# Copies to the diagonal of the inverse's tile by DMA instead of ScalarE, in an eight-core kernel of gated linear attention and a mixture of experts

## The chip, the cores and the metric

The kernel runs on the eight cores of one Trainium2 chip, in one launch. The metric is the time on the device in microseconds of the slowest core. A core has TensorE (PE in the profile), VectorE (DVE), ScalarE (ACT), GpSimd (POOL) and SyncE (SP), which here only issues DMAs; each runs its own list of instructions in order, and they meet at semaphores.

## The reference

One block with attention and a feed-forward part over 1024 tokens of width 256, everything in float32:

```python
h = layernorm(x) * (1 + ca) + sa
q, k, v, z = split(h @ W_qkvz)      # 16 key heads, 32 value heads of 128
b, a = split(h @ W_ba)
q, k, v = silu(causal_conv4(q, k, v))
alpha, beta = exp(-exp(A_log) * softplus(a + dt_bias)), sigmoid(b)
# each value head, token by token, with the state S (128 x 128), q and k normalized:
S = alpha_t * S
S = S + k_t outer (beta_t * (v_t - S^T k_t))
o_t = S^T q_t
x = x + ga * (rmsnorm(o * silu(z)) * norm_weight) @ W_out
x = x + gb * moe(layernorm(x) * (1 + cb) + sb)    # 16 experts, 4 chosen, 4 shared parts
```

## The kernel before

Each core computes the 128 output tokens of its own and for that goes over the 1024 tokens up to them (earlier ones are zeros), in 8 chunks of 128. The work is in 16 passes n, one for each key head with its two value heads. The recurrence is worked by chunks: within a chunk it needs the inverse of a unit lower triangular matrix of 128 x 128. A pass has 16 such units (8 chunks by 2 heads), in two halves j of 8 units.

The steps of one pass: the projections of k, v0 and v1 (`k`, `v0`, `v1`: six products each into a bank, which ScalarE copies out twice, line 846 and 847); `round` on ScalarE and `split` on GpSimd divide the next weights into `w_hi` and `w_lo` for that; the convolution taps on VectorE (`k_conv`, `v0_conv`, ...); `kk` and `triangle` (GpSimd, line 1392) form the triangular matrices `am`; `wl` (VectorE, line 1196) forms the factors of the keys.

The inverse goes through these steps: `gather` writes the 16 x 16 blocks of the diagonal to memory with eight DMAs (SyncE, line 389), `blocks_in` loads them one to a partition (`nt`), `substitute` inverts them on VectorE (lines 1232 to 1242), `blocks_out` stores them and `scatter` brings them back into `xd` with eight DMAs. VectorE turns them (`turn`), TensorE and VectorE join them to blocks of 32 rows (`y0`, `u0`), and the result of the addition `u0` (line 1262) is `xc`. `xf` copies these four blocks of 32 rows of each unit from `xc` to the diagonal of `xf`, the tile of the whole inverse: four ScalarE instructions a half, line 921. Then follow `y1`, `u1` (the blocks off the diagonal, to 64 rows), `z`, `t` (to 128 rows; `z` reads the diagonal of `xf`, line 654) and `g`, which applies the inverse to the keys.

The recurrence over the chunks is `gr` (TensorE, line 699), `st` (VectorE, 1290), `ks` (TensorE, 708) and `r` (VectorE, 1276, which writes `rr`), seven times a pass, each needing the one before.

The passes overlap: while the recurrence of pass n - 3 runs, the inverse of pass n - 2 is made and the projections of pass n. The order on each engine is written by a table of slots: a step of pass n stands at 100 n plus its slot, and each engine runs its steps sorted by that number. Slots are only an order; the semaphores decide the time. An engine that waits holds everything behind it. SyncE's order in a pass is: gather, out_weights, blocks_in, decays of the next pass (`lt`, 1 MB), weights of the one after it (`wq`, 768 KB, and three of taps), blocks_out, scatter.

Of the kernel before, what the change touches and what calls it, by code (L numbers as in the profile page):

```python
# [31 lines left out]
C = 128  # L32
# [13 lines left out]
QB = 2 * BB  # L46
# [8 lines left out]
    "gate_rows": (59,), "decays_turned": (82,), "products_turned": (100,), "k": (43, 58), "v0": (71, 71),  # L55
# [4 lines left out]
}  # L60
ACT_SLOTS = {
    "exps": (-22,), "decay": (51,), "round": (37,), "k": (50, 64), "v0": (75, 78), "k_silu": (92,),
# [5 lines left out]
}  # L68
DVE_SLOTS = {
    "gates": (-18,), "residual_gates": (78,), "softplus": (41, 46, 74), "beta": (24,), "products": (80,),  # L70
    "tables": (109,), "k_conv": (79, 81, 82), "nk": (96, 96, 98), "decays": (87, 91, 91, 93), "wl": (111,),
    "v0_conv": (100, 104, 105), "v1_conv": (133, 139, 156), "q_conv": (138, 144, 146), "kq": (153,),
    "substitute": (151, 156, 159), "turn": (191, 192), "y0": (201, 208), "u0": (209, 218), "turn_again": (216, 228),
    "st": (298, 302, 310, 319, 335, 358, 369), "r": (301, 309, 316, 332, 355, 359, 370), "o1": (389,), "o2": (389,),
    "acc": (423,),
}
POOL_SLOTS = {
    "split": (50,), "triangle": (129, 137), "roots": (159,), "scale": (392,),
}
SP_SLOTS = {  # L80
# [1377 lines left out]
```

## Time and profile before

| | |
|---|---|
| median of 3 runs | 917.15 us (914.4 to 985.53) |
| profiled execution, its own time | 916.24 us |
| its span, slowest of 8 cores (core 2) | 914.5 us (the others from 901.6) |
| mean granted TensorE clock by core | 0.913 to 0.937 |
| PE, DVE, ACT, POOL busy | 87%, 72%, 71%, 21% |
| DMA | 112082 packets, 55.35 MB |

Times in the rows are microseconds from the start of the span, unless marked ns. The view by time shows start and duration, and in brackets how long the engine had been idle and what released it. PEclk is the granted clock as a share of the full one. The clock has two levels, 1.2 and 2.4 GHz. SPq is SyncE's issue queue.

### The profile page before, as it was taken

The numbers are of one execution on the slowest core, as the hardware profiler recorded it, in microseconds if no ns is written. First come the engines' busy times: TensorE is split into PE (matmuls) and PEld (weight loads), VectorE is DVE, ScalarE is ACT, GpSimd is POOL, SyncE is SP. The second block draws the span as 40 slices with busy tenths as digits, with TensorE's granted clock in tenths as the row PEclk, the third lists the DMA queues.
The fourth block names the chain that finished last, engine by engine and source line by source line (L and its number), as shares of the span: only waits on it lengthen the run. The fifth ranks groups of instructions, "written<-read, shape, count | busy, mean of one in ns | idle before, by whom it ended". The sixth has DMA issues, their size and how long they took to land.

```text
span 914.5 us, 28625 instructions; the slowest of 8 cores (901.6 to 914.5 us)
## 1 busy us (share of the span) xinstructions
PE 799.2 (87%) x11894; PEld 704.6 (77%) x11894; DVE 654.3 (72%) x1651; ACT 650.2 (71%) x1643; POOL 191.6 (21%) x136
## 2 busy tenths in 40 slices
PE   3647789999999999999999989999999899889668
PEld 3535668788888787889787878888888788778557
DVE  4968756687878787777787878777878778541334
ACT  0425586978897989797888888888888888564031
POOL 0004120304040404031313132313141413100000
PEclk9857779999999999999999999989999999797669
DMA  6132230302122222212131313131213020002900
GB/s 162 40 57 60 58 111 8 106 13 70 51 56 63 46 75 58 62 29 90 25 95 25 95 25 94 26 94 26 93 21 99 11 75 11 24 6 70 277 7 6
DMA packets 112082, 55.35 MB, mean 61 GB/s; under 512 B 81712, under 2 KB 105648, under 8 KB 109904
## 3 DMA queue, kind: packets, MB, share of 16 engines
q1 hardware_dynamic: 111952, 53.51, 21.9%
q8 instruction: 94, 1.54, 0.7%
q14 instruction: 36, 0.29, 0.1%
HBM read 49.03 MB, written 4.46 MB: 58 GB/s over the span
## 4 chain that ended last, share of the span: by engine, by line
PE 48%; ACT 24%; DVE 18%; issue 5%; DMA 3%; SPq 1%; POOL 1%; DVEq 0%; POOLq 0%; ACTq 0%
PE bank L520 9%; PE bank L699 5%; PE bank L677 4%; PE bank L708 4%; DVE wl L1196 3%; DVE cacc L1205 3%; PE bank L530 3%; ACT cacc L847 3%; PE bank L667 3%; PE bank L663 3%; PE bank L611 3%; DVE lt L1080 3%; ACT vT L890 2%; PE bank L772 2%; ACT xf L932 2%
## 5 line engine op out<-in xcount | busy, mean ns | idle before, releaser
L1205 DVE SCALAR_TENSOR_TENSOR cacc<-xpad,cw,cacc 128x1024 f32<-128x1024 f32 x96 | 124.8, 1301 | 7.9 <-ACT cacc L847 7.3
L1392 POOL TENSOR_TENSOR am<-am,lt 128x1024 f32<-128x1024 f32 x32 | 79.5, 2486 | 190.4 <-ACT am L867 190.3
L1276 DVE SCALAR_TENSOR_TENSOR rr<-bank,tab,vp 128x128 f32<-128x128 f32 x224 | 67.8, 344 | 63.7 <-PE bank L708 63.2
L520 PE MATMUL bank<-h_hi,w_hi 128*128 128x512 f32 x192 | 73.8, 467 | 32.0 <-POOL w_lo L1384 19.0
L699 PE MATMUL bank<-rr,gk 128*128 128x128 f32 x384 | 69.1, 305 | 20.7 <-DVE rr L1276 20.7
L1290 DVE SCALAR_TENSOR_TENSOR st<-st,tab,bank 128x128 f32<-128x128 f32 x192 | 57.9, 343 | 40.8 <-PE bank L699 40.3
L867 ACT ACTIVATE am<-bank,sj 128x128 f32<-128x128 f32 x256 | 73.2, 426 | 18.9 <-DVE sj L1187 18.9
L699 PEld LDWEIGHTS bank<-rr,gk 128*128 128x128 f32 x384 | 57.3, 199 | 34.5 <-DVE rr L1276 30.1
L708 PE MATMUL bank<-st,kT 128*128 128x128 f32 x448 | 78.1, 300 | 3.5 <-DVE st L1290 3.3
L1080 DVE TENSOR_TENSOR_SCAN lt<-lt,cst 128x512 f32<-128x512 f32 x64 | 75.0, 1194 | 7.7 <-DMA lt<-decays 7.7
L913 ACT ACTIVATE km<-bank,wl 128x128 f32<-128x128 f32 x256 | 74.5, 396 | 5.4 <-PE bank L626 4.3
L1404 POOL TENSOR_SCALAR ss<-ss 128x2 f32<-128x2 f32 x16 | 12.5, 778 | 295.6 <-ACT uu L969 295.6
L708 PEld LDWEIGHTS bank<-st,kT 128*128 128x128 f32 x448 | 65.5, 200 | 11.2 <-DVE st L1290 5.2
L846 ACT ACTIVATE xpad<-bank 128x512 f32<-128x512 f32 x96 | 57.4, 598 | 21.7 <-PE bank L520 21.0
L520 PEld LDWEIGHTS bank<-h_hi,w_hi 128*128 128x128 f32 x192 | 32.6, 208 | 47.3 <-issue 18.8
L847 ACT ACTIVATE cacc<-bank,cw 128x512 f32<-128x512 f32 x96 | 66.1, 689 | 0.0
L677 PE MATMUL bank<-km,xf 128*128 128x128 f32 x512 | 65.8, 284 | 0.0
L520 PE MATMUL bank<-h_hi,w_lo 128*128 128x512 f32 x192 | 65.1, 422 | 0.0
L520 PE MATMUL bank<-h_lo,w_hi 128*128 128x512 f32 x192 | 65.0, 422 | 0.0
L677 PEld LDWEIGHTS bank<-km,xf 128*128 128x128 f32 x512 | 63.1, 201 | 0.2
L1167 DVE SCALAR_TENSOR_TENSOR cacc<-xpad,cw,cacc 128x1024 f32<-128x1024 f32 x48 | 61.5, 1281 | 2.4 <-ACT cacc L847 1.3
L900 ACT ACTIVATE vp<-bank,nk 128x256 f32<-128x256 f32 x128 | 52.1, 480 | 9.7 <-DVE rr L1276 7.7
(223 smaller groups left out, 1843.8 us busy)
## 6 DMA issues: line engine op xcount, KB each, us to landing
lt<-decays SPq DMA_DIRECT2D x16, 1024.0 KB, 5.2
wq<-in_L_attn_W_qkvz SPq DMA_DIRECT2D x16, 768.0 KB, 7.3
wo<-in_L_attn_W_out SPq DMA_DIRECT2D x16, 256.0 KB, 3.0
diagonal_blocks<-am SPq DMA_DIRECT2D x128, 16.0 KB, 1.7
nt<-diagonal_blocks SPq DMA_DIRECT2D x16, 128.0 KB, 2.5
block_inverses<-xg SPq DMA_DIRECT2D x16, 128.0 KB, 1.7
xd<-block_inverses SPq DMA_DIRECT2D x128, 16.0 KB, 2.2
am<-in_L_ffn_we SPq DMA_DIRECT2D x2, 1024.0 KB, 9.4
```

Of the source, the lines that this page charges most:

```text
L520: last = PE.matmul(b[:, :], w[:, k, col - KCOL:col - KCOL + 128], h[:, k, 512 * q:512 * (q + 1)], start=(i == 0), stop=(i == len(parts) - 1))
L677: last = PE.matmul(b[:, C * i:C * (i + 1)], xf[:, u, :], km[:, u, :], start=True, stop=True)
L699: PE.matmul(GRB[:, C * h:C * (h + 1)], gk[n % 2][:, NC * h + c, :], rr[:, h, :] if c else vp[n % 2][:, c, h, :], start=True, stop=True).th ...
L708: PE.matmul(KSB[:, C * h:C * (h + 1)], keys[:, c, :], st[:, h, :], start=True, stop=True).then_inc(ks_full.sem, 1)
L847: A(cacc[t][:, 512 * j:512 * (j + 1)], b, ACT.Copy, scale=cw[n % 2][:, tap, TAPS - 1:TAPS]).then_inc(copied.sem, 1)
L867: last = A(am[n % 2][:, NC * h + c, :], b[:, C * i:C * (i + 1)], ACT.Copy, scale=sj[:, h, c:c + 1])
L913: last = A(km[:, NC * h + c, :], b[:, C * i:C * (i + 1)], ACT.Copy, scale=wl[n % 2][:, h, c:c + 1])
L1080: V.tensor_tensor_scan(d, d, cst[:, C_ID:C_ID + 512], 0.0, ALU.mult, ALU.add).then_inc(lt_ready.sem, 1)
L1167: V.scalar_tensor_tensor(out=cacc[0][:, :], in0=xpad[0][:, j:j + T], scalar=taps[:, 0, j:j + 1], in1=cacc[0][:, :], op0=ALU.mult, op1=ALU. ...
L1205: V.scalar_tensor_tensor(out=cacc[1 + h][:, :], in0=xpad[1 + h][:, j:j + T], scalar=taps[:, 2 + h, j:j + 1], in1=cacc[1 + h][:, :], op0=AL ...
L1276: V.scalar_tensor_tensor(out=rr[:, h, :], in0=KSB[:, C * h:C * (h + 1)], scalar=tab[:, n, 0, h, c:c + 1], in1=vp[n % 2][:, c, h, :], op0=A ...
L1392: P.tensor_tensor(own, own, decay, ALU.mult).then_inc(am_ready.sem, 1)
```

## The change

The step `xf` leaves ScalarE and goes to SyncE as `place_diagonals`, with the same waits: four DMAs a half, each of 32 partitions by 8 units by 32 numbers. Each half has a semaphore of its own now, which counts 64 a pass; `z` on TensorE and `turn` of the next pass on VectorE wait on it. The five slot tables are new. In a steady pass that gives these orders:

- SyncE: xf (first half), gather of the next pass, xf (second half), blocks_in, out_weights, blocks_out, decays, weights, scatter.
- VectorE: `r` of the first chunk ahead of the first v0 tap; `wl` behind `r` of the third chunk; the third v0 tap behind `st` of the fourth; `kq` behind the last v1 tap; the last part of the substitution ahead of `r` of the sixth; both turns behind three of the scans of the decays, not one behind the first.
- TensorE: `u0` of the first half behind `v1` (first half) and a `gr`; `kq` right ahead of `t`.
- ScalarE: `round` ahead of the second v1 copy; the second `p` behind the second k copy.

```diff
--- before.py
+++ after.py
@@ -52,34 +52,34 @@
 
 SLOTS = 100
 PE_SLOTS = {
-    "gate_rows": (59,), "decays_turned": (82,), "products_turned": (100,), "k": (43, 58), "v0": (71, 71),
-    "nk": (94,), "kk": (101, 117), "v1": (122, 136), "qz": (141,), "kq": (148,), "vt": (175, 176, 183, 194),
-    "y0": (203, 204), "kt": (216, 233), "u0": (220, 225), "y1": (227, 239), "u1": (238, 244), "z": (247, 265),
-    "t": (264, 284), "g": (274, 285, 285, 292), "xo": (302,), "gr": (301, 314, 323, 335, 340, 359, 372),
-    "ks": (307, 318, 329, 338, 344, 368, 375), "qs": (382,), "ux": (378,), "pu": (385,), "ot": (409,), "wo": (418,),
+    "gate_rows": (53,), "decays_turned": (73,), "products_turned": (76,), "k": (42, 59), "v0": (67, 70),
+    "nk": (97,), "kk": (102, 119), "v1": (123, 136), "qz": (142,), "kq": (161,), "vt": (175, 176, 182, 187),
+    "y0": (204, 209), "kt": (215, 232), "u0": (224, 226), "y1": (226, 239), "u1": (240, 243), "z": (249, 265),
+    "t": (264, 283), "g": (274, 287, 289, 292), "xo": (303,), "gr": (301, 319, 324, 336, 341, 360, 373),
+    "ks": (307, 320, 329, 338, 344, 367, 375), "qs": (380,), "ux": (380,), "pu": (387,), "ot": (413,), "wo": (420,),
 }
 ACT_SLOTS = {
-    "exps": (-22,), "decay": (51,), "round": (37,), "k": (50, 64), "v0": (75, 78), "k_silu": (92,),
-    "k_square": (93,), "kk": (115, 117, 117, 125), "v1": (137, 137), "qz": (147,), "q_silu": (149,),
-    "v0_silu": (156,), "q_square": (150,), "v1_silu": (160,), "vt": (184, 186, 187, 194),
-    "kt": (216, 220, 233, 249), "xf": (229, 254), "y1": (232, 246), "p": (245, 256), "z": (253, 269),
-    "t": (262, 288), "g": (283, 294, 297, 308), "xo": (308,), "u": (387,), "o1": (392,), "squares": (394,),
-    "o3": (404,), "ogt": (411,),
+    "exps": (-24,), "decay": (78,), "round": (33,), "k": (51, 52), "v0": (69, 80), "k_silu": (90,),
+    "k_square": (93,), "kk": (115, 117, 121, 125), "v1": (131, 140), "qz": (144,), "q_silu": (150,),
+    "v0_silu": (161,), "q_square": (150,), "v1_silu": (166,), "vt": (184, 184, 186, 195),
+    "kt": (216, 220, 230, 242), "y1": (226, 244), "p": (249, 258), "z": (252, 277), "t": (260, 289),
+    "g": (283, 294, 297, 300), "xo": (306,), "u": (389,), "o1": (392,), "squares": (395,), "o3": (402,),
+    "ogt": (416,),
 }
 DVE_SLOTS = {
-    "gates": (-18,), "residual_gates": (78,), "softplus": (41, 46, 74), "beta": (24,), "products": (80,),
-    "tables": (109,), "k_conv": (79, 81, 82), "nk": (96, 96, 98), "decays": (87, 91, 91, 93), "wl": (111,),
-    "v0_conv": (100, 104, 105), "v1_conv": (133, 139, 156), "q_conv": (138, 144, 146), "kq": (153,),
-    "substitute": (151, 156, 159), "turn": (191, 192), "y0": (201, 208), "u0": (209, 218), "turn_again": (216, 228),
-    "st": (298, 302, 310, 319, 335, 358, 369), "r": (301, 309, 316, 332, 355, 359, 370), "o1": (389,), "o2": (389,),
-    "acc": (423,),
+    "gates": (-24,), "residual_gates": (49,), "softplus": (-6, 2, 28), "beta": (-14,), "products": (77,),
+    "tables": (110,), "k_conv": (79, 80, 83), "nk": (98, 98, 98), "decays": (84, 89, 90, 95), "wl": (115,),
+    "v0_conv": (100, 103, 120), "v1_conv": (136, 145, 158), "q_conv": (147, 150, 150), "kq": (159,),
+    "substitute": (150, 155, 160), "turn": (191, 195), "y0": (203, 208), "u0": (209, 218), "turn_again": (211, 223),
+    "st": (298, 302, 310, 319, 335, 358, 369), "r": (299, 307, 312, 328, 351, 363, 374), "o1": (389,), "o2": (389,),
+    "acc": (435,),
 }
 POOL_SLOTS = {
-    "split": (50,), "triangle": (129, 137), "roots": (159,), "scale": (392,),
+    "split": (53,), "triangle": (115, 133), "roots": (185,), "scale": (410,),
 }
 SP_SLOTS = {
-    "weights": (-59,), "decays": (33,), "gather": (116,), "blocks_in": (123,), "out_weights": (120,),
-    "blocks_out": (152,), "scatter": (155,),
+    "weights": (-52,), "decays": (35,), "gather": (122,), "blocks_in": (125,), "out_weights": (128,),
+    "blocks_out": (130,), "scatter": (159,), "xf": (221, 223),
 }
 
 
@@ -244,8 +244,8 @@
         base = counted("substitution_steps", 2 * (BB - 1))
         inverses_stored, xd_in = counted("inverses_in_dram", 16), counted("inverses_placed", 16 * NB)
         turned = counted("blocks_turned", 2)
-        yc_ready, xc_added, xt_turned, xf_copied = (counted(w, 2) for w in (
-            "level0_product", "level0_added", "level0_turned", "level0_copied"))
+        yc_ready, xc_added, xt_turned = (counted(w, 2) for w in ("level0_product", "level0_added", "level0_turned"))
+        xf_copied = [counted(f"diagonals_placed{g}", 16 * C // QB) for g in range(2)]
         y1_done, p_done = counted("level1_product", 2), counted("level1_added", 2)
         z_done, t_done, g_done, xo_done = (counted("last_product", 2), counted("last_added", 2), counted("g_copied", 4),
                                            counted("own_inverse_turned", 1))
@@ -415,6 +415,15 @@
                     sp.dma_start(xd[BB * b:BB * (b + 1), :, at:at + BB],
                                  d_inverses[n % 2, :, b].rearrange("u i t -> i u t")).then_inc(xd_in.sem, 16)
 
+            def place_diagonals(n, j):
+
+                xc_added.need(sp, n, j + 1)
+                full["g"].need(sp, n - 1, 4)
+                full["xo"].need(sp, n - 1, 1)
+                for p in range(0, C, QB):
+                    sp.dma_start(xf[p:p + QB, UG * j:UG * (j + 1), p:p + QB],
+                                 xc[p:p + QB, UG * j:UG * (j + 1), :]).then_inc(xf_copied[j].sem, 16)
+
             weights(0)
             weights(1)
 
@@ -429,10 +438,11 @@
             sp.wait_ge(flag("decays_in_dram"), 16)
 
             steps_of = {"weights": weights, "decays": decays, "gather": gather, "blocks_in": load_blocks,
-                        "out_weights": out_weights, "blocks_out": store_inverses, "scatter": scatter}
+                        "out_weights": out_weights, "blocks_out": store_inverses, "scatter": scatter,
+                        "xf": place_diagonals}
             for n, name, j in order(SP_SLOTS):
                 if name != "weights" or n >= 2:
-                    steps_of[name](n)
+                    steps_of[name](*((n, j) if name == "xf" else (n,)))
 
 
             e1, e3 = (w.rearrange("e (k p) h -> p e k h", p=128) for w in (we1, we3))
@@ -648,7 +658,7 @@
 
                     b = fill(n, name, j)
                     p_done.need(pe, n, j + 1)
-                    xf_copied.need(pe, n, j + 1)
+                    xf_copied[j].need(pe, n, xf_copied[j].per)
                     for i in range(UG):
                         u = UG * j + i
                         last = PE.matmul(b[HB:C, HB * i:HB * (i + 1)], a[0:HB, u, HB:C], xf[0:HB, u, 0:HB],
@@ -912,14 +922,6 @@
                         c = 4 * q + i
                         last = A(km[:, NC * h + c, :], b[:, C * i:C * (i + 1)], ACT.Copy, scale=wl[n % 2][:, h, c:c + 1])
                     last.then_inc(km_done.sem, 1)
-                elif name == "xf":
-
-                    xc_added.need(act, n, j + 1)
-                    full["g"].need(act, n - 1, 4)
-                    full["xo"].need(act, n - 1, 1)
-                    for p in range(0, C, QB):
-                        last = A(xf[p:p + QB, group(j), p:p + QB], xc[p:p + QB, group(j), :], ACT.Copy)
-                    last.then_inc(xf_copied.sem, 1)
                 elif name == "y1":
                     b = filled(n, name, j)
                     for p in (QB, HB + QB):
@@ -1244,7 +1246,7 @@
                 elif name == "turn":
 
                     xd_in.need(dve, n, xd_in.per)
-                    xf_copied.need(dve, n - 1, j + 1)
+                    xf_copied[j].need(dve, n - 1, xf_copied[j].per)
                     full["y1"].need(dve, n - 1, j + 1)
                     V.transpose(xc[:, group(j), :], xd[:, group(j), :]).then_inc(turned.sem, 1)
                 elif name == "y0":
```

## Rows read from the trace of the kernel before

**Rows 1.** The page, part 1: busy us, share of the span, instructions.

```profile
PE 799.2 (87%) x11894; PEld 704.6 (77%) x11894; DVE 654.3 (72%) x1651; ACT 650.2 (71%) x1643; POOL 191.6 (21%) x136
```

**Rows 2.** Busy time by window: us, each engine's busy us, PEclk, DMA share, GB/s.

```profile
535.23:581.18 45.95, 43.48 (x735) 38.69 (x731) 37.40 (x95) 39.38 (x101) 11.97 (x9) 1.00 0.22 59
581.18:629.63 48.45, 46.46 (x735) 41.32 (x730) 37.34 (x94) 39.44 (x101) 11.96 (x9) 0.93 0.21 57
```

**Rows 3.** Waits of TensorE, 160:780, then 780:914: total us, times, longest.

```profile
PE bank L699 <- DVE rr L1276: 14.9, 25, 0.9
PE bank L520 <- ACT cacc L847: 7.4, 23, 0.4
PE bank L520 <- POOL w_lo L1384: 7.3, 13, 1.2
...
PE bank L530 <- ACT km L913: 3.0, 2, 1.6
```

**Rows 4.** `wl` by its line (min/median/max ns), then instructions by time, 439:488.

```profile
L1196 DVE TENSOR_TENSOR wl<-sj,lt x16: 180/2358/2367, 76.2 to 769.4; 128x16 f32<-128x16 f32 x16
...
441.63 2.35 POOL L1392 TENSOR_TENSOR am<-am,lt 128x1024 f32<-128x1024 f32 x1 [0.48 <-ACT am L867]
443.94 0.59 DVE L1276 SCALAR_TENSOR_TENSOR rr<-bank,tab,vp 128x128 f32<-128x128 f32 x2
...
444.33 0.75 PE L699 MATMUL bank<-rr,gk 128*128 128x128 f32 x4 [0.83 <-DVE rr L1276]
```

**Rows 5.** The copies by their line: duration ns min/median/max.

```profile
L921 ACT ACTIVATE xf<-xc x128: 398/413/419, 113.3 to 826.8; 32x256 f32<-32x256 f32 x128
```

**Rows 6.** SyncE's issues by time, 439:488, then its own waits, 300:700.

```profile
444.01 3.75 SPq L389 DMA_DIRECT2D diagonal_blocks<-am  x8
450.98 0.34 SPq L396 DMA_DIRECT2D nt<-diagonal_blocks  x1
...
457.23 0.38 SPq L363 DMA_DIRECT2D wq<-in_L_attn_W_qkvz  x1
...
465.00 0.33 SPq L403 DMA_DIRECT2D block_inverses<-xg  x1
467.19 3.77 SPq L415 DMA_DIRECT2D xd<-block_inverses  x8
...
SPq L396 <- DMA diagonal_blocks<-am: 10.4, 9, 2.7
```

**Rows 7.** DMA issues, 400:500: KB each, median us to landing.

```profile
lt<-decays SPq DMA_DIRECT2D x2, 1024.0 KB, 5.8
wq<-in_L_attn_W_qkvz SPq DMA_DIRECT2D x2, 768.0 KB, 8.1
...
nt<-diagonal_blocks SPq DMA_DIRECT2D x3, 128.0 KB, 2.3
...
xd<-block_inverses SPq DMA_DIRECT2D x16, 16.0 KB, 2.2
```

**Rows 8.** Instructions of VectorE and one of TensorE by time, 439:488.

```profile
439.67 0.41 DVE L1262 TENSOR_TENSOR xc<-bank,xc 128x256 f32<-128x256 f32 x1
...
453.92 0.29 DVE L1232 TENSOR_SCALAR xg<-nt 128x256 f32<-128x256 f32 x1
...
459.86 1.14 PE L654 MATMUL bank<-xf,am 64*64 64x64 f32 x16
...
471.32 1.22 DVE L1080 TENSOR_TENSOR_SCAN lt<-lt,cst 128x512 f32<-128x512 f32 x1
...
473.72 0.45 DVE L1249 STREAM_TRANSPOSE xc<-xd 128x256 f32<-128x256 f32 x1 [0.22 <-DMA xd<-block_inverses]
```

**Rows 9.** The first pass: SyncE's issue, the chain of waits, VectorE by time.

```profile
86.94 0.38 SPq L363 DMA_DIRECT2D wq<-in_L_attn_W_qkvz  x1
...
92.32 4.99 DMA block_inverses<-xg
...
102.63 0.45 DVE L1249 STREAM_TRANSPOSE xc<-xd 128x256 f32<-128x256 f32 x1 [5.37 <-DMA xd<-block_inverses]
```

## The prediction

> **What bounds the kernel now.** The page comes first: TensorE is busy 87% of the span, VectorE and ScalarE a little over 70% each [rows 1]. That average mixes a filling head, a draining tail and a steady stretch from about 160 to 780 us, in which one head pair follows another every 46 to 48 us. So the next view is busy time by window, one period each [rows 2]: in a clean period of 45.95 us TensorE works 43.48 and ScalarE 39.38; another is 2.5 us longer, and in it the mean granted clock is 0.93. TensorE is the bound, and what an edit off TensorE can give is only the roughly 2.4 us per period in which TensorE stands still. The view of waits says what ends them [rows 3]: in 620 us (13.3 periods) 14.9 us wait for the correction `rr` of VectorE, 7.4 for ScalarE's copy of a projection and 7.3 for GpSimd's `w_lo`, together 29.6 us.
>
> The order of instructions, with VectorE, GpSimd and TensorE side by side, shows the largest of them [rows 4]. `wl`, a product of 16 columns, took 180 ns at its fastest and 2358 ns in the median: it starts when GpSimd's second triangle product starts (441.63) and lets go when that ends (443.98). `r` stands behind it, starts at 443.94, and TensorE stands still for 0.83 us until it is there. `wl` is cheap by itself; what it costs is the length of that triangle product, and an order that puts it behind `r` moves the cost without shortening `wl`.
>
> **Removed.** Eight ScalarE copies of 413 ns a period [rows 5], 3.3 us. ScalarE isn't the bound, so they count only where TensorE waits for ScalarE. The first four stand ahead of `round`, from which GpSimd makes `w_lo`; taking out 1.65 us, and moving `round` ahead of v1's second copy, covers that wait (7.3 us in 13, so 0.56 each). The second four stand between the k and v0 copies, where 23 waits of at most 0.4 us are; 1.65 us cover these too. Both gains, 7.3 and 7.4 us, are upper ends; the lower end is nothing, if ScalarE only reaches another wait.
>
> **Reordered.** `wl` goes behind `r` of the third chunk, so the 0.83 us disappear; `r` of the first chunk goes ahead of the first v0 tap, which removes the shorter wait of about 0.3. Together that is the 14.9 us. What is late next at these places is TensorE itself. So the known gain lies between 0 and 29.6 us; as the cause of the largest part is seen directly, I take all of it and charge what is new separately.
>
> **Added on SyncE's queue.** Eight DMAs a period, each of 256 pieces of 128 bytes (32 KB). The nearest rows are the eight gathers of 256 pieces: 3.75 us for the eight issues, so 0.47 each; a scatter of as many pieces into SBUF lands in 2.2 us [rows 6, 7]. So 3.75 us of SyncE, and some 2.2 us of latency in place of 1.65 us of ScalarE (between 0.5, its issue alone, and 5.0, the longest landing of a small transfer [rows 9]). The first half can leave after the addition at 439.67 [rows 8], while the gather behind it starts only at 444.01: up to 3.9 us of cover for 1.9 us of issues, though TensorE's product for that addition now stands behind one projection and one chunk, which may eat all of it. The second half leaves behind the gather, at about 447.8, is issued by 449.7 and lands by 451.9; its reader starts at 459.86 [rows 8]. So the copy itself is hidden with some 8 us to spare, and still with 5 at the upper end. The Trainium skill, "DMA: Bandwidth & Descriptors", section "Anatomy of one DMA — SWDGE (gpsimd) path", speaks against the change: about 2.0 us fixed per DMA on that path, plus bytes over 436 GB/s, which gives an estimate of 2.1 us for each, and were four of them one behind the other, 8.3 us a half. The rows show eight issues inside 3.75 us, so the fixed part overlaps; even 8.3 us would end shortly before that reader and add nothing to the sum.
>
> What the eight issues can cost is lateness of what stands behind them. Between gather and `blocks_in` come 1.9 us of issues, in a stretch in which SyncE waits 2.7 us for the gathers anyway [rows 6]. The block load lands 2.3 us after 450.98, at 453.3, and the substitution starts at 453.92 [rows 6 to 8]: cover 0.6 us. If the first half delays the gather by 1.9 and the second the load by 1.9, that is 3.8 - 0.6 = 3.2 us a period; lower end 0.
>
> `blocks_out` now goes ahead of decays and weights, and so these, and the scatter, go behind the end of the substitution at 465.0. Before, the weights went at 457.23, the decays just ahead of them, and both were out of the way of the scatter at 467.19 [rows 6]. The head shows what happens when they are not: a store issued 5.4 us behind the weights (86.94) took 4.99 us to land, so the queue ran empty 10.4 us after their issue [rows 9]. In the middle of the run the weights land in 8.1 us [rows 7]. With weights at 465.8 the queue is empty at 473.9 to 476.2, and `xd` lands 2.2 later, 476.1 to 478.4. VectorE needed it at 473.72 [rows 8]; but the turns now stand behind two more scans (1.22 us [rows 8]) and one `r` of 0.6 [rows 4]: 476.8. New wait 0 to 1.7 us. The decays land 5.8 us [rows 7] after 465.4, at 471.2, against a scan that started at 471.3: nothing, with no cover left.
>
> So new waits lie between 0 and 3.2 + 1.7 = 4.9 us a period. I take 0.75: near the low end, as the load's cover is a wait that is there anyway, and about the middle for `xd`. 13.3 x 0.75 = 10 us.
>
> **Head and tail.** In the first pass VectorE waits 5.4 us for `xd` because the inverses were stored behind the weights [rows 9]; now they are stored first, but the scatter follows the weights, and three scans run ahead of it. I take -3 us, between 0 and -5. In the tail TensorE waits 3.0 us in two places for ScalarE's `km` copies [rows 3], behind the removed copies; -2, between 0 and -3.
>
> **Sum**, against the profiled execution, 916.2 us (914.5 of span), which is 0.9 under the median of the runs: 916.2 - 29.6 + 10 - 5 = 891.6. New waits of 0.3 to 1.3 a period give 885 to 899.
>
> **The rivals.**
> 1. No new wait at all: 916.2 - 29.6 - 5 = 882. For it: covers of 2.7 and 8 us where the copies' issues and landings fall. Against: VectorE runs without slack before the turns: at 473.72 it had to wait 0.22 us already [rows 8].
> 2. The scatter waits for the weights in full, 1.7 us a period: 882 + 23 = 905. For it: the head's row. Against: the shorter landing in the middle.
> 3. The block load comes late in full, 3.2 us: 882 + 43 = 925. For it: the small cover of 0.6. Against: the wait of 2.7 us in which the issues fall.
> 4. TensorE, packed more closely, falls more often to the lower level of its clock (half of 2.4 GHz). The longer period shows what that costs, 2.5 us at a mean of 0.93 [rows 2]. Half of that in every period, on top of the forecast: 892 + 17 = 909. For it: kq now stands right ahead of t and z, all small products, and one row shows such a period. Against: the clean one has a clock of 1.00 while TensorE is busy 95% of it.
> 5. The slower side: SyncE's order becomes the bound. Gather behind the first half, block load behind the second, then substitution, and behind its end now decays, weights and scatter: 3.2 and 1.7 add up, 4.9 us a period, and 882 + 65 = 947. It turns from gain to loss once the new waits pass 2.6 us a period (29.6 + 5 over 13.3). For it: each step waits for the one before. Against: it needs both upper bounds at once.
> That the change doesn't do what it says isn't likely: the copies leave ScalarE whatever else happens.
>
> **How the numbers follow.** Forecast 0.38, rivals in order 0.18, 0.12, 0.12, 0.08, 0.12. The likeliest case gives 892. The range of 8 in 10 goes from 876 (rival 1 with its own spread) to 925 (rival 3), and leaves out the slower case. A measurement of this kernel can tell about 2% from no change: 898.8 and 935.5 on the median of 917.15. Faster holds rival 1, nearly all of the forecast and the edge of 2 and 4: 0.54; slower 0.12; within 0.34.
>
> **What would show it.** Per period: `rr` waits on TensorE gone, `wl` still about 2.3 us or less but with no one behind it, no wait for `w_lo`, ScalarE 3.3 us less busy, period 44.5 us or so. On VectorE, waits ahead of the substitution (block load), the scans (decays) and the turns (`xd`) are the new costs; each over 1 us a period would prove me wrong in that term. If TensorE waited at z for the DMA copies, the cover of 8 us was misread. A clock well under 0.99 in the steady stretch would be rival 4.

## The result, and the profile after

The changed kernel is slower: 956.23 us median of four runs (952.55 to 960.83) against 927.28 of four of the kernel before (914.4 to 985.53), ratio 1.0444, 95% interval 1.0348 to 1.054. Forecast were 892 us and a range of 876 to 925. The profiled execution took 958.95 us (span 957.2; before 914.5). Ratios and intervals here leave out executions in which one die of the chip was disturbed (of the kernel before, 914.4 and 917.15 us are left), and two experiments below have no ratio, as only one execution of each is left.

First the page of the changed kernel, parts 1 and 4 (busy time; the chain that ended last). The same 11894 matmul instructions keep TensorE busy 42.7 us longer than in [rows 1], as much as the whole span grew; ScalarE has lost its copies; the chain runs 17% of the span through SyncE's queue.

```profile
PE 841.9 (88%) x11894; PEld 749.7 (78%) x11894; DVE 632.2 (66%) x1651; ACT 603.5 (63%) x1515; POOL 183.2 (19%) x136
...
PE 59%; SPq 17%; DVE 10%; DMA 7%; issue 4%; ACT 3%; POOL 1%; POOLq 0%; DVEq 0%; ACTq 0%
```

Next, where the time lies. The block load is issued once a pass; its line gives the first and the last issue. Before, then after:

```profile
L396 SPq DMA_DIRECT2D nt<-diagonal_blocks x16: 337/337/338, 81.1 to 778.3; - x16
```

```profile
L396 SPq DMA_DIRECT2D nt<-diagonal_blocks x16: 337/598/1900, 75.9 to 830.7; - x16
```

The fifteen passes between take 697.2 / 15 = 46.48 us each before and 754.8 / 15 = 50.32 after: +57.6 us in all. Up to the first load it is 5.2 us shorter, behind the last one 9.7 us shorter (136.2 to 126.5). 57.6 - 5.2 - 9.7 = 42.7: the whole difference of the spans. So head and tail gained and the steady stretch lost. Busy time in it, before and after (columns as in [rows 2]):

```profile
160.00:780.00 620.00, 583.99 (x9633) 518.97 (x9631) 491.58 (x1228) 523.67 (x1335) 159.54 (x106) 0.99 0.21 57
```

```profile
160.00:800.00 640.00, 605.16 (x8901) 543.22 (x8895) 440.20 (x1167) 453.93 (x1139) 142.00 (x99) 0.87 0.25 59
```

Before, that is 13.34 passes with 43.8 us of TensorE's work and 2.70 us of idling each; after, 12.72 passes with 47.6 and 2.74. The whole fifteen passes, before and after:

```profile
81.10:778.30 697.20, 649.25 (x10570) 573.75 (x10569) 542.32 (x1346) 575.68 (x1458) 172.34 (x113) 0.96 0.21 58
```

```profile
75.90:830.70 754.80, 700.55 (x10629) 625.61 (x10628) 523.26 (x1353) 535.72 (x1350) 165.59 (x113) 0.87 0.24 59
```

That is 43.3 us of work and 3.2 of idling a pass, then 46.7 and 3.6. Of the 57.6 us, 51.3 are work and 6.3 idling. **TensorE idles little longer than before; it works slower**, at a mean granted clock of 0.87 for 0.99 in the steady stretch. The core shown is the slowest one, and its clock is the lowest: on the mean of the eight cores a pass grew by 3.34 us, 2.66 of work and 0.67 of idling. Why, two views of waits (160:800) and one of order tell together. TensorE's waits first; against [rows 3], the ones for ScalarE's `cacc` and GpSimd's `w_lo` are gone, and `rr` has 11 long ones for 25 short:

```profile
PE bank L709 <- DVE rr L1278: 29.7, 11, 4.2
```

VectorE's waits in the same stretch have a new one, for the block load `nt`: 35.6 / 12.72 = 2.8 us a pass. There is none for `xd` and none for the decays.

```profile
DVE xg L1234 <- DMA nt<-diagonal_blocks: 35.6, 12, 4.5
```

And one pass by time, all engines (start, duration, engine and line), to be read against [rows 4, 6, 8]:

```profile
445.54 6.95 SPq L415 DMA_DIRECT2D xd<-block_inverses  x8
...
467.84 0.42 DVE L1264 TENSOR_TENSOR xc<-bank,xc 128x256 f32<-128x256 f32 x1 [1.81 <-PE bank L540]
468.12 2.36 POOL L1394 TENSOR_TENSOR am<-am,lt 128x1024 f32<-128x1024 f32 x1 [0.64 <-ACT am L877]
468.29 3.56 SPq L424 DMA_DIRECT2D xf<-xc  x4
471.94 5.27 SPq L389 DMA_DIRECT2D diagonal_blocks<-am  x8
477.26 2.57 SPq L424 DMA_DIRECT2D xf<-xc  x4
479.87 0.60 SPq L396 DMA_DIRECT2D nt<-diagonal_blocks  x1
...
482.37 0.29 DVE L1234 TENSOR_SCALAR xg<-nt 128x256 f32<-128x256 f32 x1 [3.31 <-DMA nt<-diagonal_blocks]
484.93 0.95 PE L709 MATMUL bank<-rr,gk 128*128 128x128 f32 x4 [3.02 <-DVE rr L1278]
...
490.13 1.96 PE L664 MATMUL bank<-xf,am 64*64 64x64 f32 x16
```

The triangle product ends at 470.48. The gather could start then, but the first four copies hold SyncE until 471.85; it starts 1.5 us late, takes 5.27 us for 3.75, and the next four copies take 2.57. SyncE finds all gathers landed (its wait of up to 2.7 us in [rows 6] is gone), yet issues the load 9.4 us after the triangle's end; before it was 7.0. The substitution starts 11.9 us after the triangle for 9.9, and VectorE, which has no other work left, comes to it 1.4 us sooner than before: 2.0 + 1.4 is the wait of 3.3. Behind the substitution's first steps on VectorE stands `rr`, and TensorE stops for 3.02 us.

These are single passes, and that of [rows 6] has the longest of SyncE's waits for the gathers. In the mean of the 14 passes before and 13 after whose triangle product ends between 150 and 780 us, the load is issued 6.0 us behind that end before and 9.1 after. The gather starts 1.1 us later, its issues take 5.1 us for 4.0, and 2.9 us for 2.0 pass from its end to the load; the substitution starts 12.2 us behind the triangle for 9.9.

What follows the stop is in windows of 4 us of the same pass: the clock falls to half behind it and stays there, though TensorE is then busy without a gap; it is at the full level again only in the last window. The product at z shows it: 1.96 us here, 1.14 before [rows 8].

```profile
476.00:480.00 4.00, 4.00 (x73) 3.28 (x72) 2.96 (x5) 3.34 (x11) 0.00 (x0) 1.00 0.25 34
480.00:484.00 4.00, 1.90 (x12) 1.22 (x10) 1.34 (x8) 3.55 (x8) 0.00 (x0) 1.00 0.43 110
484.00:488.00 4.00, 3.07 (x23) 3.06 (x24) 3.69 (x16) 0.70 (x2) 0.00 (x0) 0.67 0.03 6
488.00:492.00 4.00, 4.00 (x36) 3.56 (x34) 3.59 (x16) 1.74 (x3) 2.16 (x2) 0.50 0.00 0
492.00:496.00 4.00, 4.00 (x13) 3.37 (x13) 0.61 (x2) 1.01 (x2) 0.00 (x0) 0.55 0.41 113
496.00:500.00 4.00, 4.00 (x33) 3.77 (x33) 1.63 (x5) 3.62 (x7) 0.00 (x0) 1.00 0.98 298
```

Last, prices by line: duration of an issue, min/median/max in ns, then `wl`, which is no longer caught behind the triangle product [rows 4].

```profile
L389 SPq DMA_DIRECT2D diagonal_blocks<-am x128: 311/449/1991, 70.8 to 827.6; - x128
...
L424 SPq DMA_DIRECT2D xf<-xc x128: 591/610/1752, 105.9 to 869.7; - x128
...
L1198 DVE TENSOR_TENSOR wl<-sj,lt x16: 174/178/2255, 68.6 to 821.5; 128x16 f32<-128x16 f32 x16
```

### The profile page after: what moved, and what is told of

Same layout as the page of the kernel before. It is cut to its first block, busy times and chain, and to the rows that moved or that the text cites. A ratio compares the mean times of both kernels' runs of the same rounds, so it can differ in the third digit from the quotient of the medians.

```text
span 957.2 us, 28625 instructions; the slowest of 8 cores (927.7 to 957.2 us)
## 1 busy us (share of the span) xinstructions
PE 841.9 (88%) x11894; PEld 749.7 (78%) x11894; DVE 632.2 (66%) x1651; ACT 603.5 (63%) x1515; POOL 183.2 (19%) x136
## 4 chain that ended last, share of the span: by engine, by line
PE 59%; SPq 17%; DVE 10%; DMA 7%; issue 4%; ACT 3%; POOL 1%; POOLq 0%; DVEq 0%; ACTq 0%
PE bank L530 9%; SPq L424 8%; SPq L389 7%; PE bank L709 6%; PE bank L718 5%; PE bank L687 5%; PE bank L540 5%; DMA nt<-diagonal_blocks 4%; PE bank L677 4%; PE bank L673 4%; PE bank L664 3%; PE bank L621 3%; PE bank L594 2%; PE bank L586 2%; PE bank L782 2%
## 5 line engine op out<-in xcount | busy, mean ns | idle before, releaser
L1394 POOL TENSOR_TENSOR am<-am,lt 128x1024 f32<-128x1024 f32 x32 | 76.7, 2397 | 155.1 <-ACT am L877 155.1
L709 PE MATMUL bank<-rr,gk 128*128 128x128 f32 x384 | 72.3, 316 | 37.9 <-DVE rr L1278 37.8
L709 PEld LDWEIGHTS bank<-rr,gk 128*128 128x128 f32 x384 | 59.5, 211 | 51.8 <-DVE rr L1278 48.5
L530 PE MATMUL bank<-h_hi,w_hi 128*128 128x512 f32 x192 | 79.0, 497 | 15.3 <-POOL w_lo L1386 8.8
L718 PE MATMUL bank<-st,kT 128*128 128x128 f32 x448 | 87.0, 324 | 3.6 <-DVE st L1292 2.6
L718 PEld LDWEIGHTS bank<-st,kT 128*128 128x128 f32 x448 | 70.6, 218 | 11.0 <-DVE st L1292 4.1
L945 ACT ACTIVATE xf<-bank 64x512 f32<-64x512 f32 x32 | 18.9, 591 | 80.6 <-PE bank L677 80.6
L530 PE MATMUL bank<-h_lo,w_hi 128*128 128x512 f32 x192 | 68.8, 444 | 0.0
L687 PE MATMUL bank<-km,xf 128*128 128x128 f32 x512 | 68.6, 285 | 0.0
L1398 POOL TENSOR_TENSOR nk<-nk,half 128x8 f32<-128x8 f32 x16 | 26.3, 1646 | 214.2 <-DVE nk L1222 214.2
```

The costliest lines, as they stand in the source:

```text
L530: last = PE.matmul(b[:, :], w[:, k, col - KCOL:col - KCOL + 128], h[:, k, 512 * q:512 * (q + 1)], start=(i == 0), stop=(i == len(parts) - 1))
L687: last = PE.matmul(b[:, C * i:C * (i + 1)], xf[:, u, :], km[:, u, :], start=True, stop=True)
L709: PE.matmul(GRB[:, C * h:C * (h + 1)], gk[n % 2][:, NC * h + c, :], rr[:, h, :] if c else vp[n % 2][:, c, h, :], start=True, stop=True).th ...
L718: PE.matmul(KSB[:, C * h:C * (h + 1)], keys[:, c, :], st[:, h, :], start=True, stop=True).then_inc(ks_full.sem, 1)
L1394: P.tensor_tensor(own, own, decay, ALU.mult).then_inc(am_ready.sem, 1)
```

## The experiments

Eleven kernels. All ratios are to the kernel before, on the same chip. The medians are of all executions, so kernels are compared by their ratios.

| kernel | median us | ratio | interval |
|---|---|---|---|
| changed kernel | 956.23 | 1.0444 | 1.0348 to 1.054 |
| both halves behind the load | 931.09 | 1.0174 | 1.0118 to 1.0229 |
| new orders, copies on ScalarE | 923.79 | 1.0031 | 0.9992 to 1.007 |
| old orders, copies by DMA | 958.98 | none (one execution, 955.58) | |
| second half behind the load | 903.83 | none (one execution, 889.65) | |
| two blocks ahead, six behind | 878.63 | 0.9484 | 0.9433 to 0.9535 |
| copies from GpSimd's queue | 872.62 | 0.9507 | 0.9452 to 0.9562 |
| kernel before, eight spare DMAs | 941.49 | 1.0266 | 1.0225 to 1.0306 |
| changed kernel with filler products | 925.87 | 1.0043 | 0.9999 to 1.0086 |
| old orders, GpSimd's queue | 911.31 | 0.9955 | 0.992 to 0.999 |
| kernel before, `wl` behind `r` | 914.64 | 0.9989 | 0.9953 to 1.0025 |
| old orders, GpSimd's queue, three reorderings | 920.85 | 1.0008 | 0.996 to 1.0056 |

**Where in SyncE's order the copies stand.** Theory: they make the block load late. The rival: the loss lies in the other new orders.

```
-    "blocks_out": (130,), "scatter": (159,), "xf": (221, 223),
+    "blocks_out": (130,), "scatter": (159,), "xf": (226, 227),
```

> The changed kernel, with both halves of the diagonal DMAs moved behind the block load on SyncE (slots 226 and 227 instead of 221 and 223), all else as it is. Queue theory: the profile of the changed kernel has VectorE waiting 35.6 us in 12 periods for the block load, TensorE 29.7 us for rr behind it, and a granted clock of 0.87 in the steady stretch against 0.99 before. With the load no longer behind the copies these waits fall below 0.5 us a period, the clock goes back to 0.97 or more, and the time comes to 885 to 905 us. Orders theory (the new slot tables cost by themselves, wherever the DMAs stand): the rr waits and the low clock stay and the time stays above 940 us. Clock theory (TensorE loses its clock to the denser order, not to the stall): the waits go, the clock stays below 0.92, and the time stays above 920 us.

The ratio falls from 1.0444 to 1.0174, but not below 1, and the time misses the 885 to 905 us of the queue theory. VectorE's wait for the load is 2.7 us in 620 instead of 35.6 in 640. TensorE has a new one, in z, for the copies themselves; its view of waits, 160:800, and its busy time:

```profile
PE bank L664 <- DMA xf<-xc: 27.5, 12, 3.7
...
160.00:780.00 620.00, 587.03 (x8990) 527.23 (x8989) 444.56 (x1174) 457.30 (x1148) 141.96 (x99) 0.91 0.25 62
```

So the load was what was late, and the copies can't all go behind it: the stall only moved, and the clock is low here too. A clock of 0.91 and a time above 920 us are also what the clock theory (a denser order is enough) had forecast; this kernel doesn't tell the two apart, but the later ones with the same table for TensorE do: their clock is 0.96 to 0.99 on the cores shown.

```
-    "blocks_out": (130,), "scatter": (159,), "xf": (221, 223),
+    "blocks_out": (130,), "scatter": (159,), "xf": (221, 226),
```

> The changed kernel with only the second half of the DMAs behind the block load (slot 226); the first half stays ahead of the gather. Queue theory: the 2.6 us of issues between gather and load are gone, the 1.5 us by which the gather starts late stay. The wait of VectorE for the load falls from 3.0 to about 0.5 us a period and the time comes to 895 to 920 us, between the changed kernel and the one with both halves behind. If the first half is the dear one, the wait stays above 2 us and the time above 935 us.

The execution that is left took 889.65 us, just under the 895 to 920 that were expected. The rows are of the profiled one (896.69 us), of core 2, its fastest at 863.0 us (TensorE's waits, then VectorE's, then busy time):

```profile
PE bank L709 <- DVE rr L1278: 12.5, 13, 2.9
...
DVE xg L1234 <- DMA nt<-diagonal_blocks: 13.1, 12, 2.2
...
160.00:780.00 620.00, 598.77 (x10067) 536.64 (x10066) 484.17 (x1288) 498.00 (x1262) 149.55 (x109) 0.99 0.26 63
```

Four issues moved past the load take VectorE's wait from 35.6 us in 640 to 13.1 in 620, 0.9 a pass where 0.5 was expected. The clock is back at 0.99 on this core, and at 0.95 to 0.96 on the other three of its die (0.91 to 0.92 on these four in the changed kernel).

**Which part of the change it is.** The new orders with the copies left on ScalarE, and the DMA copies in the old orders:

```
ACT_SLOTS:
+    ... "xf": (229, 256), ...
SP_SLOTS:
-    ... "xf": (221, 223),
```

> The changed kernel's slot tables with the copies back on ScalarE (xf at slots 229 and 256), no DMA for them. Queue theory: no stall at the substitution, clock at 0.97 or more, 890 to 910 us; it lies above the kernel with the DMAs behind the load by what 3.3 us of ScalarE a period are worth, 0 to 10 us. Orders theory: 940 us or more, and the low clock stays. If it comes out below the version with DMAs, the DMAs cost something even where nothing waits behind them.

```
-    "blocks_out": (152,), "scatter": (155,),
+    "blocks_out": (152,), "scatter": (155,), "xf": (215, 219),
```

> The orders of the kernel before, with the copies as DMAs around the gather (first half ahead of it, second half between gather and out_weights), as in the changed kernel. Queue theory: the load comes late here too, by 8 issues of about 0.6 us less a cover of 0.6 us, so 2 to 4 us a period less what the orders' own idle time takes up: 930 to 960 us, with VectorE's wait for the block load at 2 us or more a period. Orders theory: within 1% of the kernel before, 905 to 925 us.

The loss comes with the DMAs in SyncE's queue: 955.58 us in the old orders, where the kernel before has 915.64 on that chip, and a ratio of 1.0031 for the new orders alone. TensorE's waits of the first, and of VectorE the one of interest; then TensorE's waits with the new orders and ScalarE:

```profile
PE bank L709 <- DVE rr L1278: 26.2, 25, 2.8
...
DVE xg L1234 <- DMA nt<-diagonal_blocks: 30.9, 13, 4.0
```

```profile
PE bank L663 <- ACT xt L945: 19.8, 13, 1.5
```

The new orders alone gain nothing either, as they are made for a ScalarE without the copies: the copy `xt` that z waits for is now up to 1.5 us late in every pass. This was not foreseen: 890 to 910 us were expected, and 923.79 is the median.

**The issues alone.** The kernel before, its copies left on ScalarE, and eight more DMAs a pass of the same pieces into a tile that nobody reads:

```
+            def spare(n, j):
+                ...
+                    sp.dma_start(idle[p:p + QB, UG * j:UG * (j + 1), :], xc[p:p + QB, UG * j:UG * (j + 1), :]) ...
SP_SLOTS:
+    ... "spare": (215, 219),
```

> The kernel before in all its work and orders, ScalarE copies included, plus eight DMAs a pass of the same pieces (32 rows by 8 units by 128 bytes) into a tile that nobody reads, four ahead of the gather and four between gather and out_weights. Queue theory: the block load comes late as in the kernel of the old orders with DMAs (2.1 us of wait a period there), TensorE stalls behind it, the clock falls, and the time is 940 to 965 us although nothing was taken from or given to any engine. Theory that the loss comes from the data path (z, turns or engines that wait for the DMA's data): nobody waits for these, so 912 to 922 us.

1.0266 with nobody reading them. The turn of the next pass has to wait until they have read `xc`, but no such wait is in the trace. TensorE's waits, VectorE's for the load:

```profile
PE bank L709 <- DVE rr L1287: 20.7, 28, 2.4
...
DVE xg L1242 <- DMA nt<-diagonal_blocks: 13.0, 9, 2.7
```

In the old order eight DMAs cost 2.7%, and what comes late is again the load. Whether it is their issues or their traffic, the next two kernels tell: they move the same bytes.

**Taking the issues out of the load's way.** First, only two of the eight stay ahead of the gather, rows 0 to 63 of the first half, which z reads; the other six go behind the load. Rows 64 to 127 count on a semaphore of their own, and g waits for it instead of z (the turns of the next pass wait for both):

```
-    ... "xf": (221, 223),
+    ... "xf": (221, 226, 227, 228),
-                for p in range(0, C, QB):
+                for p in ((0, QB) if k < 2 else (HB, HB + QB)):
...
+                    xf_rest.need(pe, n, 64)
```

> The changed kernel with SyncE's order split further: only the two blocks of the first half that z reads (rows 0 to 63) go ahead of the gather, two issues; the other six go behind the block load, those of the second half that z reads first. With the second half alone behind the load, VectorE still waited 9.1 us in 8 periods for the load on a core in a clock of 0.95 (1.1 us each), and the gather started behind four issues of 2.8 us. Queue theory: two issues fewer ahead of the gather give back 1.2 us of those, the wait falls below 0.5 us, TensorE's 6.7 us for rr in 400 us nearly vanish, and the time comes 5 to 12 us below the 904 us of that kernel. If the load's wait is no longer what costs, it stays within 4 us of it.

Ratio 0.9484, some 20 us under the kernel with only the second half behind the load (870.46 for 889.65), where 5 to 12 were expected; the load's wait is 0.4 us a pass, as expected. SyncE by time, VectorE's two waits, and the busy time of 160:780, all of this kernel:

```profile
465.19 1.26 SPq L426 DMA_DIRECT2D xf<-xc  x2
467.34 5.05 SPq L390 DMA_DIRECT2D diagonal_blocks<-am  x8
473.64 0.34 SPq L397 DMA_DIRECT2D nt<-diagonal_blocks  x1
474.02 4.80 SPq L426 DMA_DIRECT2D xf<-xc  x6
...
DVE xg L1237 <- DMA nt<-diagonal_blocks: 5.4, 7, 1.7
DVE xc L1255 <- DMA xd<-block_inverses: 4.1, 5, 1.1
...
160.00:780.00 620.00, 604.02 (x10111) 542.56 (x10109) 483.56 (x1288) 497.71 (x1261) 147.63 (x108) 0.98 0.26 63
```

Second, the changed kernel with the same eight DMAs issued by GpSimd, and SyncE's order without them:

```
-    "split": (53,), "triangle": (115, 133), "roots": (185,), "scale": (410,),
+    "split": (53,), "triangle": (115, 133), "roots": (185,), "scale": (410,), "xf": (234, 254),
-                    sp.dma_start(xf[p:p + QB, ...
+                    P.dma_start(xf[p:p + QB, ...
```

> The changed kernel with the eight copies issued by GpSimd's queue (slots 234 and 254, behind its second triangle product and behind split), none by SyncE. Queue theory: nothing of SyncE stands behind them, so the block load comes early, no wait of VectorE for it. The price moves to GpSimd, whose issue of a DMA is not in any trace here: if one costs 0.6 us as on SyncE, w_lo comes 2.4 us later at most and z finds its blocks in time: 880 to 900 us. If one costs over 1.5 us, z on TensorE or the first product of k waits 2 us or more a period and the time is 920 us or more.

Ratio 0.9507, which the intervals don't tell from the 0.9484, and a median below the 880 to 900 us expected. Issue durations; VectorE's wait for the load; busy time:

```profile
L1391 POOL DMA_DIRECT2D xf<-xc x128: 582/582/813, 110.7 to 777.4; - x128
...
DVE xg L1225 <- DMA nt<-diagonal_blocks: 0.6, 2, 0.3
...
160.00:780.00 620.00, 608.49 (x10113) 546.80 (x10112) 483.43 (x1289) 498.83 (x1263) 216.32 (x224) 0.97 0.26 64
```

An issue costs hardly less here (582 ns for 610); it only stands in a queue where nothing urgent is behind it. TensorE idles 11.5 us in 620, 0.8 a pass for 2.7.

**The stall or the clock.** The changed kernel with nine products of the identity (128x128, into a part of a bank that nobody reads) a pass, ahead of the product that stalls:

```
+                    if c == 5:
+                        for i in range(9):
+                            PE.matmul(GRB[:, 256 + C * (i % 2):256 + C * (i % 2 + 1)], ident, ident, start=True, stop=True)
```

> The changed kernel with nine more products of 128 by 128 a pass on TensorE, identity by identity into an unused part of a bank, right where TensorE waits about 2.7 us for rr of the fifth chunk; nobody reads them. They are 2.5 us of work in a gap of 2.7. Clock theory (the stall of 2 to 3 us is what lets the clock fall to the lower level, and the slower matmuls after it cost as much as the stall): the clock of the steady stretch rises from 0.87 to 0.95 or more and the time falls by 15 to 35 us, though TensorE does more. If the clock falls for another reason, the clock stays at 0.90 or below and the time stays within 5 us of the changed kernel or rises.

More work, and faster than the changed kernel: 1.0043 for 1.0444. VectorE's wait for the load is as long as ever; TensorE's clock is not:

```profile
DVE xg L1237 <- DMA nt<-diagonal_blocks: 41.4, 12, 4.9
...
PE bank L712 <- DVE rr L1281: 15.5, 10, 2.6
...
160.00:780.00 620.00, 597.77 (x9610) 540.32 (x9610) 457.61 (x1199) 471.92 (x1188) 144.91 (x104) 0.97 0.26 61
```

Its passes take (790.6 - 76.0) / 15 = 47.64 us by the load's line, and in these fifteen TensorE is busy 674.2 us, 28.2 of it with the spare products. So the real work takes 43.1 us a pass, as in the kernel before (43.3), and not 46.7. 2.7 of the 3.8 us that a pass had grown are the clock's, at least; the late load alone is the other 1.2 at most.

**What the gains are worth singly.** GpSimd's queue in the old orders; the kernel before with only `wl` moved behind `r`; and the first with three reorderings (`wl`; `r` of the first chunk at 299; `round` at 36 and v1 at 135):

```
-    "split": (50,), "triangle": (129, 137), "roots": (159,), "scale": (392,),
+    "split": (50,), "triangle": (129, 137), "roots": (159,), "scale": (392,), "xf": (238, 255),
```

> The orders of the kernel before with the copies issued by GpSimd's queue (slots 238 and 255), so that neither ScalarE makes them nor SyncE issues them. It asks how much of the gain of the good placements (ratio 0.95 to the kernel before with the new orders) is the freed 3.3 us of ScalarE alone. By the prediction's sum, ScalarE's part of TensorE's waits is 7.3 + 7.4 us of 29.6, at most 15 us: ratio 0.985 to 0.99, with the rr waits of 14.9 us still there. If the new orders are needed for nothing, the ratio is 0.96 or less; if ScalarE's time is worth nothing without them, 0.995 or more.

```
-    ... "wl": (111,),
+    ... "wl": (117,),
```

> The kernel before with one slot changed: wl goes behind r of the third chunk (slot 117 instead of 111). The prediction priced this at 0.83 us a pass, 10.8 us over 13 steady passes: 903 to 908 us beside 916, ratio 0.985 to 0.99, and the longer of the two rr waits gone. If something else is late next at the same place, ratio 0.995 or more.

> The kernel of old orders with GpSimd's queue, and the three reorders that the prediction named: wl behind r of the third chunk, r of the first chunk ahead of the first v0 tap, round ahead of the second v1 copy. If these three and the freed ScalarE make up the gain, as the sum of 29.6 us had it, the ratio is 0.955 to 0.97, close to the new orders with GpSimd's queue (0.951). If the rest of the new tables carries much of it, 0.98 or more.

0.9955, 0.9989 and 1.0008: nearly nothing, where the whole of it gives 0.951. The kernel with `wl` behind `r` shows how. `wl` is down to 144 ns and the `rr` waits fall from 14.9 [rows 3] to 4.8; `w_lo` grows from 7.3 to 10.4, `cacc` falls from 7.4 to 5.2. TensorE's idling in 620 us falls from 36.0 to 24.8, close to the 10.8 us that were priced. But its busy time rises by as much, from 583.99 to 595.19, at a clock of 0.97 for 0.99:

```profile
PE bank L520 <- POOL w_lo L1384: 10.4, 13, 1.2
PE bank L520 <- ACT cacc L847: 5.2, 18, 0.4
PE bank L699 <- DVE rr L1276: 4.8, 14, 0.5
...
L1196 DVE TENSOR_TENSOR wl<-sj,lt x16: 141/144/1214, 76.6 to 771.5; 128x16 f32<-128x16 f32 x16
...
160.00:780.00 620.00, 595.19 (x9684) 528.68 (x9684) 466.76 (x1233) 523.65 (x1339) 160.37 (x106) 0.97 0.21 57
```

This is the slowest core, which sets the time. On the mean of the eight cores a pass of the three kernels, in the order above, takes 45.50, 45.83 and 45.64 us for 46.17 before; on their slowest cores the clock of this stretch is 0.96, 0.97 and 0.95. So the waits do go and the mean core gains a little, and the slowest core loses most of it again by its clock. Why the clock falls there is open.

In the one with three reorderings a wait comes up that no other kernel has, `km` of ScalarE in every pass, and 8.8 us of load waits stay on VectorE:

```profile
PE bank L531 <- ACT km L914: 9.7, 13, 0.7
DVE xg L1225 <- DMA nt<-diagonal_blocks: 8.8, 7, 2.6
```

## Why the prediction was wrong

**The step that failed** is the term for new waits: 0.75 us a pass taken out of bounds of 0 to 4.9, with the block load near its low end because its 1.9 us of issues come "in a stretch in which SyncE waits 2.7 us for the gathers anyway". The load's wait was 2.8 us a pass, close to its own upper bound of 3.2. The cover was misread first: 2.7 us is the longest of nine waits, and the line in [rows 6] has 10.4 us for all nine, 1.2 each. It was real and was used up, and three things came on top: the first half of the copies was still being issued when the triangle product ended (gather 1.5 us late in the pass shown, 1.1 in the mean), the gather took 5.1 us for 4.0 in the mean, and VectorE, with its work moved elsewhere, came sooner to the substitution (1.4 us in the pass shown, 0.4 in the mean). The slower gather belongs in part to the new orders, as it takes 4.3 us with the copies in GpSimd's queue. The price of an issue, 0.47 us by the gather, was 0.61 in the median, and the eight took 6.1 us in the pass shown instead of 3.75. Both kernels with the DMAs in the old orders show a wait for the load too (13.0 us with the spare ones, 30.9 with the copies, in 620), so it comes with the DMAs and not with the new orders.

**What was not in the sum** is the bigger part. By the prediction's own arithmetic 2.8 us a pass give 882 + 37 = 919. Against the 958.95 measured, idling came out 1 us lower than that, head and tail 10 us lower, and TensorE's busy time in the fifteen passes 51 us higher: 3.4 us a pass. With filler products the work was back at 43.1 us a pass, while the load stayed as late, so this part is the clock's. A stall of some 3 us in one piece did here what about as much idle time in pieces of up to 1.2 us [rows 3] did not. Length alone doesn't decide: a wait of 2.9 us is in the rows of the kernel with the second half behind the load, at a clock of 0.99, but its thirteen are 1.0 us in the mean, and the changed kernel's eleven 2.7. The Trainium skill, "TensorE: Matmul & The Clock Gate", section "Part 1: The HAM clock gate (the "warmup" mystery)", says that the slow level is the default and that it takes activity to be let out of it; by that rule a product that is of no use pays in a stall, and the filler kernel agrees, 1.0444 to 1.0043.

**The other steps.**
- That TensorE is the bound and that all there is to gain are its waits: right, and it is what the two good versions live on.
- The removed waits: right in the trace (no `cacc`, no `w_lo`; `wl` at 178 ns with nobody behind it), but their sum is not a sum of times. With `wl` alone moved, idling fell about as priced and the slowest core's work grew by as much (0.9989), and the three reorderings with the copies off ScalarE still gave nothing (1.0008).
- ScalarE 3.3 us less busy a pass: 46.7 us in 16, so 2.9. The copies are hidden from z: right; no wait there, and the kernel that has one shows what it would look like.
- Weights and decays ahead of the scatter: rightly near nothing in the steady stretch. The scatter's issues went from 3.77 to 6.95 us and its landing from 2.2 to 4.4 us (median), but the turns had been moved back as far.
- Head and tail: -5, measured -5.2 and -9.7. Part of the tail's is that the load now stands later in its pass; how much is open.
- Rival 4 named the clock, with the wrong cause and a third of its size (17 us for 51): kq ahead of t and z is in `new orders, copies on ScalarE` too, with a clock of 0.96 there, and 0.98 in the two-blocks kernel.
- Rival 5 (947) came nearest: the place was SyncE's order, and the turning point of 2.6 us was passed by 2.8. But it needed both bounds at once, and its wait for `xd` didn't come; one bound with the clock was enough.
- Rival 1 (882), the change without a new wait, put the gain too small: such kernels measure 0.948 to 0.951, which is 869 to 871 us on the profiled execution before. In the GpSimd version a pass takes (739.3 - 76.0) / 15 = 44.22 us, 34 us less in fifteen; head and tail give the other 14.5 of 48.4.

**Left open:** why a single issue of SyncE sometimes takes 1.7 to 2.0 us; why the new orders on ScalarE, and the three kernels with single gains, have a lower clock (0.95 to 0.97) than the kernel before; and whether filler products would gain on the two good versions as well, which was not tried.

## What to carry to other kernels

A DMA that replaces a copy is paid in its issuing queue: list what is urgent behind it there, price the issues by their own slowest rows, and don't book a wait as cover unless the work ahead of it starts on time; book the mean of such waits, not the longest. Where the bounding engine is TensorE, a new stall of some 3 us must be costed twice, once as itself and once as the products behind it at half clock. A small wait that goes shortens the idling, but not surely the time: here the slowest core's products then ran at a lower clock, and only the two kernels that left 11.5 and 16 us of idling in 620, at clocks of 0.97 and 0.98, have a ratio under 0.99.

## What the runs showed of the hardware that was not expected

- Behind one stall of 3.02 us the lower level lasted some 10 us (the windows at 0.67, 0.50 and 0.55 make 2.6, 4 and 3.6 us of it), over products that left no gap; nine spare products in the stall kept the steady clock at 0.97 for 0.87.
- Issues of 256 pieces of 128 bytes took 610 ns each on SyncE and 582 on GpSimd, in the median. The Trainium skill, "DMA: Bandwidth & Descriptors", section "Issuing engines are not separate DMA queues", says that spreading DMAs over engines saves only the issuing time, which it calls "usually small relative to the DMA itself". Both halves hold here, as an issue of 0.6 us stands beside a landing of 2.0 us; but where these issues stood was the difference between 1.0444 and 0.9507.
- `wl`, 16 columns on VectorE, took 2358 ns beside GpSimd's product [rows 4] and 144 to 178 ns where it was moved out of its way. The Trainium skill, "SBUF — State Buffer", section "SBUF: two separate sides", has the rule: a VectorE operation with two inputs in SBUF and a GpSimd operation that reads SBUF exclude each other for a whole instruction. The rows agree: `wl` reads two tiles of SBUF and lasts as long as that product (2.35 us).
